# Group norm in two quadrants, expert rows scattered onto the output, and a word store of gate sums

## What was changed

- Group norm: the head sums of the first and second 256 tokens go to partitions 0 to 31 and 32 to 63 (`sel` is padded with zeros to 32 columns), so that square root, reciprocal and the split into high and low parts work on 64x256 and not on 4x512. `selT` gets a second copy for the second half.
- The mixer stores the residual straight into `out`; `xmid` goes. `mb` loads four modulation rows, gb included, and gb is stored from SBUF into the table beside each token's row. A table row has 272 + 256 + 1 = 529 words.
- Rank loads the probabilities back, multiplies them with the transposed selection, sums over experts and takes the reciprocal; a store of 128x128 single words puts it into the last word of every table row. POOL alone waits for it, before its first gather.
- Experts gathers rows of 529 words, the gate is probability times that reciprocal, the product also takes gb, and the scatter adds 256 words to `out`. The output rows have one buffer of 8 tiles where they had two; the scatter before must have ended first.
- `acc`, its 32 zero stores in lora and the stage combine are gone.

```diff
 TW = C + E
-AW = C + 1
+GBC = TW
+DENC = GBC + C
+RW = DENC + 1
...
                 if nxt:
-
-                    sp.dma_start(dram["acc"].rearrange("(b c p) d -> b p c d", c=NC, p=P)[nxt.n], blank[:, :, :])\
-                      .then_inc(blanked.sem, 16)
...
-        sel = sb("sel", [P, CT, H])
-
-        HL = 32 + H
-        selT = sb("selT", [HL, CT, P])
+        sel = sb("sel", [P, CT, 32])
+
+        TQ = T // 2
+        selT = sb("selT", [P, 2, CT, P])
...
-            for at in (0, 32):
-                sp.dma_start(std[at:at + H, 0:C], ins["selT"].rearrange("h c p -> h (c p)")).then_inc(w_in.sem, 16)
+            sp.dma_start(sel[:, :, 0:H], ins["sel"]).then_inc(w_in.sem, 16)
+            for k in range(4):
+                sp.dma_start(xh[32 * k:32 * k + H, k % 2, :], ins["selT"].rearrange("h c p -> h (c p)")).then_inc(w_in.sem, 16)
...
                     need(sp, h2_done, mid, back=2)
-                    sp.dma_start(mb[:, mid.odd, :, :], dram["mod"][mid.n, 0:3, :].unsqueeze(0).to_broadcast([P, 3, C]))\
+                    need_dma(sp, gb_out, mid, back=2)
+                    sp.dma_start(mb[:, mid.odd, :, :], dram["mod"][mid.n, 0:4, :].unsqueeze(0).to_broadcast([P, 4, C]))\
                       .then_inc(x_in[mid.odd].sem, 16)
                 if old:
                     tl.wait_drained(sp, old, "WO1")
-                    sp.dma_start(dram["xmid"][old.n].rearrange("(c p) d -> p c d", p=P), xm[:, :, :])\
+                    sp.dma_start(dram["out"][old.n].rearrange("(c p) d -> p c d", p=P), xm[:, :, :])\
                       .then_inc(xm_out.sem, 16)
                     need(sp, soft, old)
-                    sp.dma_start(dram["table"].rearrange("(b c p) d -> b p c d", c=NC, p=P)[old.n], tbl[:, old.odd, :, :])\
-                      .then_inc(tbl_out[old.odd].sem, 16)
+                    settle(sp, keep)
+                    sp.dma_start(dram["table"].rearrange("(b c p) d -> b p c d", c=NC, p=P)[old.n][:, :, 0:TW],
+                                 tbl[:, old.odd, :, :]).then_inc(tbl_out[old.odd].sem, 16)
+                    sp.dma_start(dram["table"].rearrange("(b c p) d -> b p c d", c=NC, p=P)[old.n][:, :, GBC:GBC + C],
+                                 mb[:, old.odd, GB:GB + 1, :].to_broadcast([P, NC, C])).then_inc(gb_out[old.odd].sem, 16)
...
                     for c in range(CT):
-                        last = nc.tensor.matmul(tl.tile("SS")[0:H, :], sel[:, c, :], ysq[:, c, :],
-                                                start=(c == 0), stop=(c == CT - 1))
+                        for k in range(2):
+                            last = nc.tensor.matmul(tl.tile("SS")[32 * k:32 * k + 32, 0:TQ], sel[:, c, :],
+                                                    ysq[:, c, k * TQ:(k + 1) * TQ], start=(c == 0), stop=(c == CT - 1))
...
                     need(pe, rs_done, old)
                     for c in range(CT):
                         tl.wait_free(pe, old, f"RB{c}")
-                        tl.fill(nc.tensor.matmul(tl.tile(f"RB{c}")[:, :], selT[:, c, :].bitcast(F32R), rs[:, :].bitcast(F32R),
-                                                 start=True, stop=True), f"RB{c}")
+                        for k in range(2):
+                            last = nc.tensor.matmul(tl.tile(f"RB{c}")[:, k * TQ:(k + 1) * TQ], selT[:, k, c, :].bitcast(F32R),
+                                                    rs[:, :].bitcast(F32R), start=True, stop=True)
+                        tl.fill(last, f"RB{c}")
...
                     tl.wait_filled(dve, old, "RB1", back=1)
-                    nc.vector.reciprocal(std[0:H, :], std[0:H, :]).then_inc(rs_step.sem, 1)
+                    nc.vector.reciprocal(std[:, :], std[:, :]).then_inc(rs_step.sem, 1)
                     need(dve, rs_step, old, 1)
-                    high_part(nc, rs[0:H, :], std[0:H, :]).then_inc(rs_step.sem, 1)
+                    high_part(nc, rs[0:HD, :], std[:, :]).then_inc(rs_step.sem, 1)
                     need(dve, rs_step, old, 2)
-                    low_part(nc.vector, rs[32:HL, :], std[0:H, :], rs[0:H, :]).then_inc(rs_done.sem, 1)
+                    low_part(nc.vector, rs[HD:P, :], std[:, :], rs[0:HD, :]).then_inc(rs_done.sem, 1)
...
-                    tl.drain(nc.scalar.activation(std[0:H, :], tl.tile("SS")[0:H, :], ACT.Sqrt, bias=eps4[:, :]), "SS")
+                    tl.drain(nc.scalar.activation(std[:, :], tl.tile("SS")[0:HD, 0:TQ], ACT.Sqrt, bias=eps4[:, :]), "SS")
...
+            rows = dram["table"].rearrange("(n p) d -> p n d", p=P)
+            sp.dma_start(probs[:, :, :], rows[:, :, C:TW]).then_inc(probs_in, 16)
             sp.wait_ge(ranked, 1)
             for j in range(SEG):
                 sp.dma_start(dram["count"][:, j * W:(j + 1) * W], run[j * E:(j + 1) * E, :]).then_inc(stored, 16)
+            sp.wait_ge(den_ready, 1)
+            sp.dma_start(rows[:, :, DENC:RW], grec[:, :].unsqueeze(2), allow_slow_non_contiguous=True).then_inc(keep["den_in"], 16)
             sp.wait_ge(stored, 16 * SEG)
...
+            pe.wait_ge(chosen, 1)
+            for g in range(G):
+                last = nc.tensor.transpose(psT[g // 4][:, (g % 4) * P:(g % 4 + 1) * P], taken[:, g * P:(g + 1) * P],
+                                           keep["ident"][:, :])
+            last.then_inc(back, 1)
...
+            dve.sem_inc(chosen, 1)
             nc.vector.tensor_tensor_scan(run[:, :], ones[:, :], taken[:, :], 0.0, ALU.mult, ALU.add).then_inc(counted, 1)
             dve.wait_ge(counted, BITS + 4)
             dve.wait_ge(summed, BITS + 4)
             link(nc.vector.tensor_copy(off[:, :], psN[:, 0:1]))
             nc.vector.tensor_scalar(run[:, :], run[:, :], off[:, :], None, ALU.add).then_inc(ranked, 1)
+
+            dve.wait_ge(back, 1)
+            dve.wait_ge(probs_in, 16)
+            pv = probs[:, :, :].rearrange("p (j g) e -> p g j e", j=SEG)
+            kv = picked[:, :, :, :].rearrange("p j g e -> p g j e")
+            per = G // nb
+            for k in range(nb):
+                gs = slice(k * per, (k + 1) * per)
+                last = nc.vector.tensor_tensor(kv[:, gs, :, :], pv[:, gs, :, :],
+                                               psT[k][:, 0:per * P].rearrange("p (g j e) -> p g j e", g=per, j=SEG), ALU.mult)
+            link(last)
+            link(nc.vector.tensor_reduce(gsum[:, :], picked[:, :, :, :].rearrange("p j g e -> p (j g) e"), AX.X, ALU.add))
+            link(nc.vector.scalar_tensor_tensor(out=gsafe[:, :], in0=gsum[:, :], scalar=0.0, in1=gsum[:, :],
+                                                op0=ALU.is_le, op1=ALU.add))
+            nc.vector.reciprocal(grec[:, :], gsafe[:, :]).then_inc(den_ready, 1)
...
-        rows = sb("rows_in", [P, 2, BLK, TW])
+        rows = sb("rows_in", [P, 2, BLK, RW])
...
                     need_dma(dve, gathered, mid)
-                    nc.vector.tensor_copy(gate[:, mid.odd, :].unsqueeze(2), rows[:, mid.odd, :, bass.ds(mid.n + C, 1)])\
-                      .then_inc(gate_done.sem, 1)
+                    nc.vector.tensor_tensor(gate[:, mid.odd, :].unsqueeze(2), rows[:, mid.odd, :, bass.ds(mid.n + C, 1)],
+                                            rows[:, mid.odd, :, DENC:RW], ALU.mult).then_inc(gate_done.sem, 1)
                     need(dve, gate_done, mid)
-                    need_dma(dve, scattered, mid, back=2)
-                    need(dve, out_done, mid, back=1)
+
+                    prev = Row(mid.n - 1, mid.half - 1 + mid.odd, 1 - mid.odd)
+                    need_dma(dve, scattered, prev)
                     for j in range(YJ):
                         ks = list(range(2 * j, min(2 * j + 2, BLK)))
+                        at = 2 * (j % 2)
+
+                        need(dve, out_done, mid, 2 * (j - 1))
                         xb.wait_filled(dve, mid, f"Y{j}")
-                        xb.drain(nc.vector.tensor_tensor(ysum[:, ks[0]:ks[-1] + 1, :],
+                        xb.drain(nc.vector.tensor_tensor(ysum[:, at:at + len(ks), :],
                                                          xb.tile(f"Y{j}")[:, 0:len(ks) * C].rearrange("p (k d) -> p k d", d=C),
                                                          b2[:, mid.odd, :].unsqueeze(1).to_broadcast([P, len(ks), C]), ALU.add),
                                  f"Y{j}")
-                        if j == 0:
-                            nc.vector.tensor_copy(out[:, mid.odd, :, C:AW], gate[:, mid.odd, :].unsqueeze(2))
                         xb.wait_drained(dve, mid, f"Y{j}")
                         for k in ks:
-                            nc.vector.tensor_scalar(out[:, mid.odd, k, 0:C], ysum[:, k, :], gate[:, mid.odd, k:k + 1], None,
-                                                    ALU.mult).then_inc(out_done.sem, 1)
+                            nc.vector.scalar_tensor_tensor(out=out[:, k, :], in0=ysum[:, at + k % 2, :],
+                                                           scalar=gate[:, mid.odd, k:k + 1],
```

(116 more changed lines are left out.)

## What the kernel has to compute

```python
h = layernorm(x) * (1 + ca) + sa
y = wkv6(r, k, v, w, u)                       # recurrence over the tokens, r k v w from h
yh = y.reshape(B, T, N, HEAD)                 # group norm: one mean and variance per token and head
yn = (yh - yh.mean(-1)) / jnp.sqrt(yh.var(-1) + 1e-05 * N)
yn = yn.reshape(B, T, C) * gamma + beta
x = x + ga * (yn * g @ Wo.T)                  # ga: one row of 256 per batch
h = layernorm(x) * (1 + cb) + sb
xn = h / rms(h) * norm_weight
probs = softmax(xn @ router_weight.T + router_bias)
_, idx = top_k(logits.T, 1024)                # per expert
y = gelu(xn[idx] @ fc1 + b1) @ fc2 + b2       # per expert
contrib = y * gates[:, :, None]               # gates = probs.T at idx
output = zeros.at[flat_idx].add(contrib)
gate_sums = zeros.at[flat_idx].add(gates)
output = where(gate_sums > 0, output / gate_sums, output)
return x + gb * output                        # gb: one row of 256 per batch
```

## Where the time went without the edit

| stage | from us | what the trace shows |
|---|---|---|
| lora | 24 to 265.6 | 93 to 187 us: DMA busy 0.88, DVE 54.98, ACT 59.25, PE 58.11, POOL 40.74 of 94 us |
| mixer | 265.6 to 2499.3 | 2240 to 2333 us: PE busy 88.24 of 93 us |
| rank | 2499.3 to 2669.9 | DVE in a chain of short steps; eight stores of counts at its end, from 2662.6 |
| experts | 2669.9 to 3534.3 | first gather issued at 2690.8, last scatter at 3525.95; 2800 to 3540 us: PE busy 688.64 of 740 us |
| combine | 3534.3 to 3731.6 | 3540 to 3640 us: DMA busy 0.90, PE 0, DVE 35.47, POOL 39.70 of 100 us |

### Profiler output for the unedited kernel

One profiled execution on the slowest core, in us unless ns is written; L12 is line 12 of the kernel. 1 busy time (PEld: TensorE's weight loads), 2 busy tenths in 40 slices (PEclk: granted clock), 3 DMA queues, 4 the chain that ended last, 5 costly groups with the idle time before them and its releaser, 6 DMA issues. The chain is left out here.

```text
span 3731.6 us, 89816 instructions
## 1 busy us (share of the span) xinstructions
PE 2959.6 (79%) x36468; PEld 2033.9 (55%) x36468; DVE 2337.8 (63%) x4537; ACT 1039.1 (28%) x1891; POOL 1455.5 (39%) x1096
## 2 busy tenths in 40 slices
PE   4658999999989989989989999841199999999700
PEld 3544455555555455555545555531188888888600
DVE  4544766657557567566566566647577777787433
ACT  3642333243242332333323324220022111222100
POOL 2434334343333333333334333310145665555433
PEclk7889999899899899899989889865599999999855
DMA  6871111111111111111111111100224433344398
GB/s 193 279 232 48 33 38 58 38 42 48 38 57 38 33 58 38 32 58 38 52 39 38 58 32 38 40 25 0 76 67 90 95 82 85 80 84 93 61 285 275
DMA packets 255828, 288.54 MB, mean 77 GB/s; under 512 B 16504, under 2 KB 225792, under 8 KB 255392
## 3 DMA queue, kind: packets, MB, share of 16 engines
q1 hardware_dynamic: 230944, 249.03, 21.2%
q0 software_dynamic: 24576, 34.68, 5.6%
HBM read 170.15 MB, written 113.51 MB: 76 GB/s over the span
## 5 line engine op out<-in xcount | busy, mean ns | idle before, releaser
L1132 POOL TENSOR_TENSOR x<-tt,hpm 128x512 f32<-128x512 f32 x320 | 382.9, 1217 | 652.6 <-DVE tt L919 640.0
L676 PE MATMUL lv<-RF,KG 64*32 64x64 f32 (+1 forms) x20480 | 269.2, 208 | 123.8 <-issue 63.2
L676 PEld LDWEIGHTS lv<-RF,KG 64*32 64x32 f32 x20480 | 242.8, 113 | 208.4 <-issue 206.1
L1724 ACT ACTIVATE logits<-xb,b 128x512 f32<-128x512 f32 x256 | 167.8, 688 | 622.1 <-PE xb L1587 482.2
L129 POOL TENSOR_TENSOR w_low<-w,w_high 128x2048 fp32r<-128x2048 f32 x32 | 154.8, 4838 | 440.9 <-DVE w_high L125 440.9
L919 DVE SCALAR_TENSOR_TENSOR tt<-pj,col,bam 128x512 f32<-128x512 f32 x320 | 232.3, 745 | 97.3 <-PE pj L649 45.9
L1604 PE MATMUL xb<-w_high,h_high 128*128 128x256 f32 x1024 | 292.2, 285 | 0.0
L1604 PE MATMUL xb<-w_high,h_low 128*128 128x256 f32 x1024 | 289.7, 283 | 0.0
L1604 PE MATMUL xb<-w_low,h_high 128*128 128x256 f32 x1024 | 289.7, 283 | 0.0
L649 PE MATMUL pj<-hs,BpP 128*128 128x512 f32 x512 | 259.2, 630 | 3.0 <-ACT hs L1206 3.0
L1757 POOL DMA_INDIRECT scratch_acc<-out_rows,token x128 | 207.8, 1624 | 62.7 <-issue 37.2
(11 more groups left out here) (236 smaller groups left out, 6440.7 us busy)
## 6 DMA issues: line engine op xcount, KB each, us to landing
scratch_table<-tbl SPq DMA_DIRECT2D x32, 544.0 KB, 3.8
scratch_acc<-blank SPq DMA_DIRECT2D x32, 514.0 KB, 4.7
a_in<-scratch_acc SPq DMA_DIRECT2D x32, 514.0 KB, 4.5
x<-in_x_dram SPq DMA_DIRECT2D x32, 512.0 KB, 4.4
scratch_hT<-hp SPq DMA_DIRECT2D x32, 512.0 KB, 3.1
hpm<-scratch_hT SPq DMA_DIRECT2D x32, 512.0 KB, 5.1
xm_in<-in_x_dram SPq DMA_DIRECT2D x32, 512.0 KB, 5.6
scratch_xmid<-xm SPq DMA_DIRECT2D x32, 512.0 KB, 4.0
```

Of the source, the lines that this page charges most:

```text
L676: last = nc.tensor.matmul(lv.tile(f"{job}{o}")[32 * q:32 * q + 32, at:at + wide], KG[rows, row.odd, c, t0:t0 + 32], R, start=True, stop=True)
L1132: nc.gpsimd.tensor_tensor(x5[:, slot, c, :], tt[:, (2 * s + c) % T_RING, :], hp[:, row.odd, c, 1:T + 1], ALU.add).then_inc(x5_done.sem, 1)
L1724: xb.drain(nc.scalar.activation(h_raw[:, f // 2 % 2, f % 2, :], xb.tile(f"H{g}{f}")[:, 0:TB], ACT.Gelu, bias=b1[:, mid.odd, f:f + 1]), f"H ...
```

## Measured

The kernel now needs 4.7% less time.

The changed kernel takes 3550.82 us (median of four runs, 3549.62 to 3551.71) where the kernel before takes 3724.92 us (3723.13 to 3726.99): a ratio of 0.9532, with a 95% interval of 0.9516 to 0.9549. It is 174.1 us faster. In all rows PE is TensorE, PEld its loading of weights, DVE VectorE, ACT ScalarE, POOL GpSimd, and SPq the queue from which SyncE issues transfers.

A forecast was written before the change was run, and what follows sets the result against it. It took the last stage as bound by DMA and the mixer by PE, with first-stage waits on engines. Sum: 3724.9 - 196 - 18 - 5 + 50 + 2 + 5 = 3563 us, range 3530 to 3603.

The forecast's parts named there:

- six terms of the sum: Whole kernel: last stage -196, mixer -18, first stage -5, word store +50, longer ranking +2, experts +5 us.
- the mixer: Group norm in the mixer: three DVE steps take about half on 64x256, counted as 18 us less.
- the last stage: End of the kernel: DMA-bound stage removed outright, only the last scatter's landing remains, about 196 us less.
- the cap: Mixer: PE, the bounding engine, waited for the factors only 24.0 us in all, against 70 us of DVE freed.
- narrower matmuls: Mixer: four narrower matmuls for two give some of the gain back; 18 us counted in all.
- The word store: Ahead of the first gather: 16384 packets of 4 bytes hold up queued loads, 50 us more on the path.
- the price of one: Word store: 55 ns a packet, the average at some 1.1 KB, so 16384 take 56 us on 16 engines.
- The experts: Experts stage: 128 products of 0.31 us become three-operand ones of 0.48 us, 5 us more.
- First stage: Start of the kernel: 32 zero stores fall away, but waits name engines, not a load; 5 us less.
- rank: Rank stage: the longer ranking costs 2 us more.

## Looking back

### Why the prediction was right in sum, and which steps missed

The forecast was 3563 us (3530 to 3603) and the kernel takes 3550.8, against 3724.9 before. Direction, range and main cause were right. Of the six terms of the sum two were clearly off, against each other, and a third, the mixer, came near its measured size for a wrong reason.

**The main cause is the stage that is gone.** The forecast gave 196 us for the last stage, which read the accumulated rows and the residual back, divided, added and stored. From the issue of the last scatter to the end the kernel before took 205.7 us and the changed one takes 8.3, a difference of 197.4 us. With that stage alone taken out, and the residual stored straight to the output, the kernel took 3527.8 us beside 3726.2: 198.4 us less. The rest of the change costs some 23 us net.

**The mixer: 18 us forecast, 31.3 us between the two profiled runs, 22.7 us between the means of three traces each.** The forecast halved the chain of reciprocal, cast and subtraction on DVE (VectorE), and it did fall from 4425 to 2438 ns a batch. The step that failed was the cap: the forecast took the 24.0 us that PE (TensorE) waited for the factors as all that could be had, and let narrower matmuls give some back. With DVE's chain alone shortened (half of the factors left out) the kernel became 82 us faster. PE's wait for the factors fell from 24.0 to 4.2 us, but its waits for another tile of DVE, ahead of the matmuls of the recurrence, also fell, from 59.0 to 41.0, and in all PE stood idle for 35 us less of the stage; the time at half clock fell with it from 424 to 325 us, and the stage from 2233.7 to 2152.5.

And the reshaped matmuls cost more than was thought: the head sums in two column groups alone, with DVE's chain as before, made the kernel 47 us slower (3778.6 beside 3731.4). They took 48.2 us of PE and not 75.6, yet PE stood idle for 284.0 us of the stage and not 235.6, with 563 us at half clock. The whole group norm alone gave 37 us (3688.9 beside 3725.9). So two large effects that the forecast did not have stand against each other, and that the 18 us came near is luck. What moved the clock is open: in these two runs PE's idle time and the time at half clock went the same way, but with the whole group norm alone PE idled 255.4 us and only 363 us passed at half clock. In the changed kernel the mixer is some 16 us longer than with the group norm alone (one trace of it). What of the other edits does that (the extra store of gb per batch is one) wasn't tried.

**The word store was priced too high: 50 us forecast, 20.2 us measured.** The store writes 16384 single words, and the step that failed was the price of one, 55 ns, taken from the mean of packets of 1.1 KB. The 16384 words landed in 23.4 us, at most 23 ns each on 16 engines. The Trainium skill, DMA: Bandwidth & Descriptors, section "Specifications", says that transfers need 512 bytes or more for line rate. The trace agrees: 64 KB in 23.4 us are under 3 GB/s on 16 engines together, where packets of 1.1 KB at 55 ns are some 20 GB/s on each. The way in which the store costs was forecast rightly: the load of the counts stands behind it in SyncE's queue (its issue took 18.29 us instead of 0.83), while the wait of POOL (GpSimd) for the words was over 18.9 us before the gather. With words stored before the search, the first gather came 21.0 us after the count load was issued, and not 41.1, and the kernel took 3527.7 us.

**The experts were priced too low: 5 us forecast, 23.9 us measured.** The forecast gave the three-operand products 5 us, which is 0.3 us in each of 16 experts, and no effect on the clock. Each expert ends with two products of gate and output on DVE; in the changed kernel this last pair takes 0.91 us where it took 0.62. PE, which waits behind it for the next expert's split rows, idled 2.62 us where it had idled 2.34, and began layer one at 0.51 of its clock. So 96 matmuls took 23.5 us where they took 22.1, in 14 stretches at half clock, where the kernel before had 3. The 11 more make about 11 x 1.5 = 17 us, and 0.3 us in each of 16 experts 5 us, together 22 of the 23.9. With the last pair made short again (its factor gb left out) the stage fell from 859.1 to 835.2 us, the same as before the change, and the kernel to 3527.2 us. The reverse, the long pair in the kernel before, gave 10.3 us in the stage and seven stretches: at such waits the drop comes in some experts and not in others.

**First stage and rank.** The first stage gained 2.2 us for a forecast of 5: its waits named engines and not loads, and without the 32 zero stores it hardly became shorter. (Over the whole stage GpSimd waited 149.5 us for `var` and PE 101.4 us for `xn`; the 103.7 and 74.0 us given above for the kernel before are those from 60 us on.) Rank grew by 2.9 us for a forecast of 2.

The net miss is 12 us. The words were priced 30 us too high, the experts 19 us too low, and the mixer's gain 5 to 13 us too low, so the sum is nearer than its parts because they partly cancelled.

### What to carry to other kernels

A stage that only reads back, combines and stores is worth its whole length when the combination can be folded into work that has room; look first for such a stage. Where PE waits on another engine at a fixed place, ask what the granted clock does behind the wait: 0.3 us more of idle time per expert went with 1.5 us more of matmuls in most of them. And where a chain on another engine gets shorter, the one wait for its result is no cap on the gain: 2 us less of DVE per batch gave 82 us where PE's wait for that result was 24.0 us; look at all waits for that engine and at the time at half clock. And a transfer that nobody urgent waits for still holds up all that its queue has behind it: put it ahead of a long stretch of compute, or behind the loads that matter.

### What the runs showed of the hardware that was not expected

- Less work on PE made the kernel slower. Two column groups cut the head sums from 75.6 to 48.2 us of PE in 32 batches, and the kernel lost 47 us (median); in its profiled run PE was idle for 284.0 instead of 235.6 us of the mixer, and 563 instead of 424 us passed at half clock.
- Nearly the same idle time of PE, behind 16 short transposes, did not always lead to the same clock: in the kernel before the clock fell at one of twelve waits of 2.33 to 2.44 us, in a variant of it with longer last products at five of twelve of 2.60 to 2.65 us, and in the changed kernel at eleven of twelve of 2.62 to 2.72 us.
- A store of 16384 single words took 23.4 us with little else in flight; stored right behind the load of the probabilities it took 32.4 us.
